# Graph network on one core: six gathered columns of destination rows issued by SyncE instead of GpSimd

**Profiler page.** One profiled execution on the slowest core, in us unless ns is written; L12 is line 12 of the kernel. 1 busy time (PEld: TensorE's weight loads), 2 busy tenths in 40 slices (PEclk: granted clock), 3 DMA queues, 4 the chain that ended last, 5 costly groups with the idle time before them and its releaser, 6 DMA issues.

```text
span 1306.2 us, 11442 instructions
## 1 busy us (share of the span) xinstructions
PE 525.4 (40%) x2415; PEld 395.6 (30%) x2415; DVE 744.5 (57%) x1695; ACT 306.9 (23%) x580; POOL 953.3 (73%) x994
## 2 busy tenths in 40 slices
PE   1465554445555556233231312332220467455500
PEld 1243332223333233222221212222220466445500
DVE  6665444545544567777777766777665555433420
ACT  0142222222222222222222221222221222112100
POOL 6777777777777775477767775777777777777775
PEclk9997776777777776666656556666665555555555
DMA  1211111111111110122222221222211000000000
GB/s 30 52 14 20 13 20 20 20 20 20 20 20 20 20 20 22 48 85 87 87 86 80 87 57 46 74 73 73 73 44 43 14 12 12 11 11 11 11 11 8
DMA packets 44549, 48.88 MB, mean 37 GB/s; under 512 B 21097, under 2 KB 41200, under 8 KB 44528
## 3 DMA queue, kind: packets, MB, share of 16 engines
q0 software_dynamic: 31488, 15.74, 7.9%
q1 hardware_dynamic: 12880, 32.82, 7.0%
q10 hardware_dynamic: 160, 0.10, 0.0%
HBM read 26.52 MB, written 22.52 MB: 38 GB/s over the span
## 4 chain that ended last, share of the span: by engine, by line
POOL 59%; issue 23%; PE 5%; DMA 5%; DVE 5%; SPq 1%; ACT 1%; POOLq 0%; DVEq 0%; ACTq 0%
POOL x_ring L492 23%; POOL y_ring L492 23%; POOL out_dram L573 12%; DMA y_ring<-y_by_slot,si_ring 2%; PE bank L783 2%; DMA brow<-in_L_gnn_b_dram 2%; SPq L392 1%; PE bank L654 1%; DVE sc_in L1296 1%; PE bank L661 1%; PE bank L773 1%; DVE bank L1272 1%; DMA y_by_slot<-j_y,j_i 0%; DVE sc_out L1208 0%; PE bank L647 0%
## 5 line engine op out<-in xcount | busy, mean ns | idle before, releaser
L492 POOL DMA_INDIRECT y_ring<-y_by_slot,si_ring x392 | 370.1, 944 | 128.8 <-issue 126.4
L573 POOL DMA_INDIRECT out_dram<-o_ring,di_ring x196 | 192.6, 983 | 61.3 <-issue 60.4
L492 POOL DMA_INDIRECT x_ring<-in_x_dram,si_ring x196 | 193.2, 986 | 59.7 <-issue 59.4
L492 POOL DMA_INDIRECT x_ring<-in_x_dram,di_ring x196 | 191.9, 979 | 60.6 <-issue 60.3
L1195 DVE SCALAR_TENSOR_TENSOR hits<-bank,src,place 128x196 f32<-128x196 f32 x196 | 74.8, 419 | 209.7 <-PE bank L620 204.9
L737 PE MATMUL bank<-ident,x1d 128*128 128x128 f32 x196 | 43.4, 377 | 256.4 <-DVE x1d L1283 256.4
L737 PEld LDWEIGHTS bank<-ident,x1d 128*128 128x128 f32 x196 | 34.7, 200 | 259.8 <-issue 243.9
L783 PE MATMUL bank<-wf,ZT 128*128 128x32 f32 x392 | 87.9, 392 | 27.8 <-ACT ZT L1025 27.8
L783 PEld LDWEIGHTS bank<-wf,ZT 128*128 128x128 f32 x392 | 88.1, 332 | 33.3 <-ACT ZT L1025 33.3
L639 PE MATMUL bank<-ident,x_ring 128*128 128x128 f32 x98 | 26.8, 416 | 174.2 <-DMA x_ring<-in_x_dram,si_ring 165.0
L753 PEld LDWEIGHTS bank<-wd,x1T 128*128 128x128 f32 x392 | 79.9, 281 | 3.9
(11 more groups left out here) (264 smaller groups left out, 1278.5 us busy)
## 6 DMA issues: line engine op xcount, KB each, us to landing
xin<-in_x_dram SPq DMA_DIRECT2D x13, 960.0 KB
out_dram<-od SPq DMA_DIRECT2D x13, 960.0 KB
y_ring<-y_by_slot,si_ring POOLq DMA_INDIRECT x392
y_by_slot<-T SPq DMA_DIRECT2D x27, 224.0 KB, 2.0
x_ring<-in_x_dram,di_ring POOLq DMA_INDIRECT x196, 2.4
x_ring<-in_x_dram,si_ring POOLq DMA_INDIRECT x196, 2.4
out_dram<-o_ring,di_ring POOLq DMA_INDIRECT x196, 2.1
brow<-in_L_gnn_b_dram SPq DMA_DIRECT2D x1, 192.0 KB
```

The costliest lines, as they stand in the source:

```text
L492: nc.gpsimd.indirect_dma_start(out=ring, out_offset=None, in_=table, in_offset=bass.IndirectOffsetOnAxis(ap=idx[:, s, k:k + 1], axis=0)).t ...
L573: nc.gpsimd.indirect_dma_start(out=out[:, :], out_offset=bass.IndirectOffsetOnAxis(ap=di_ring[:, s, k:k + 1], axis=0), in_=o_ring[:, s, k, ...
```

**Old kernel.**

| what | value |
|---|---|
| median of 3 runs | 1306.51 us (1302.88 to 1309.0) |
| the profiled execution | 1307.98 us, span 1306.2 us |
| mean granted TensorE clock | 0.647 |
| busy: GpSimd, VectorE, TensorE, ScalarE | 73%, 57%, 40%, 23% of the span |
| indirect transfers of GpSimd | 196 + 196 (x), 392 (y), 196 (scatter) |
| chain that ended last | GpSimd 59%, issue 23%, TensorE 5%, DMA 5%, VectorE 5% |
| first y gather, behind the message stage | 535.70 us |

**Task.**

```python
# x: 100000 x 32, src, dst: 25000 edges, dst sorted
x_j, x_i = x[src], x[dst]
h = relu(concat([x_i, x_j - x_i]) @ W1 + b1); h = relu(h @ W2 + b2); h = relu(h @ W3 + b3)
m = h @ W4 + b4
x = layernorm(x + segment_sum(m, dst) / maximum(count(dst), 1))
# the second layer: Chebyshev convolution over the same edges
Tx1 = prop(x); Tx2 = 2 * prop(Tx1) - x      # prop gathers v[src], weighs, sums by dst
x = layernorm(x + relu(x @ W[0] + Tx1 @ W[1] + Tx2 @ W[2] + b))
```

**Patch.** The destination gathers of six columns leave GpSimd: the last column (13) of chunks 3, 5, 7, 9 and 11, and column 7 of chunk 13. SyncE fetches the node numbers of such a column to one partition, loads them into registers 32 at a time, and issues one transfer of 128 bytes for each of the 128 rows, into a side buffer (cz, free in this stage). ScalarE copies the column from there into x_ring at the start of its chunk. The first pair of chunks is written out ahead of the loops of GpSimd and TensorE. SyncE's loop over the y1 stores is written out too: column i, then the stores of chunks 2i and 2i + 1.

```diff
+        FAR = [(2 * i + 3, C - 1) for i in range(LOOPS - 2)] + [(LAST, E0[1] - 1)]
+        NF = len(FAR)
+        far_i = y_ring[0:1, :, :, :].rearrange("p a n f -> p (a n f)").bitcast(I32)
+        far_x = cz[:, 0:NF, :]
...
+            sp.wait_ge(v_row, 2)
+                for i, (c, k) in enumerate(FAR):
+                    t = c * C + k
+                    sp.dma_start(far_i[0:1, i * P:(i + 1) * P], dst_row[:, t:t + 1]).then_inc(s_fari, 16)
             sp.dma_start(xin[:, :, :], x_d[:, 0:R, :]).then_inc(s_xin, 16)
...
-            with sp.Fori(0, LAST) as c:
+            def store_y1(c):
                 need(sp, v_y1, c + 1)
-                sp.dma_start(y1_st[:, bass.ds(c * C, C), :], T1[:, bass.ds(c * C, C), :]).then_inc(s_y1, 16)
+                sp.dma_start(y1_st[:, c * C:(c + 1) * C, :], T1[:, c * C:(c + 1) * C, :]).then_inc(s_y1, 16)
+            def far_rows(i):
+                for b in range(P // 32):
+                    _, nodes = nc.values_load_multi_w_load_instructions(
+                        far_i[0:1, i * P + b * 32:i * P + (b + 1) * 32], engines=[mybir.EngineType.SP], min_val=0,
+                        max_val=N - 1, skip_runtime_bounds_check_because="clamped to the last node")
+                    for q, node in enumerate(nodes):
+                        p = b * 32 + q
+                        sp.dma_start(far_x[p:p + 1, i, :], x[bass.ds(node, 1), :]).then_inc(s_farx, 16)
+                sp.wait_ge(s_farx, (i + 1) * (16 * P))
+            sp.wait_ge(s_fari, 16 * NF)
+            for i in range(NF):
+                far_rows(i)
+                store_y1(i * 2)
+                store_y1(i * 2 + 1)
+            store_y1(LAST - 1)
...
-            def x_chunk(c, s, end=False):
+            def x_chunk(c, s, end=False, far=None):
...
-                    rows(s, x_ring[:, s, k, 0:D], x[:, :], di_ring, k, done)
+                    if far is None or k != FAR[far][1]:
+                        rows(s, x_ring[:, s, k, 0:D], x[:, :], di_ring, k, done)
                     rows(s, x_ring[:, s, k, D:2 * D], x[:, :], si_ring, k, done)
-            with pool.Fori(0, LOOPS - 1) as i:
+            x_chunk(0, 0)
+            x_chunk(1, 1)
+            with pool.Fori(1, LOOPS - 1) as i:
                 x_chunk(i * 2, 0)
-                x_chunk(i * 2 + 1, 1)
+                x_chunk(i * 2 + 1, 1, far=0)
             x_chunk(LAST - 1, 0)
-            x_chunk(LAST, 1, end=True)
+            x_chunk(LAST, 1, end=True, far=NF - 1)
...
+                if s == 1 and v == 1 and far:          # TensorE, second part of an odd chunk
+                    pe.wait_ge(a_farx, i)
...
+            def far_column(i, c, k):                   # ScalarE
+                act.wait_ge(s_farx, (i + 1) * (16 * P))
+                need(act, a_xd, c - 1)
+                nc.scalar.copy(x_ring[:, 1, k, 0:D], far_x[:, bass.ds(i, 1), :].rearrange("p n f -> p (n f)")).then_inc(
+                    a_farx, 1)
...
                 look(c + 1, 0, 1 - s)                  # ScalarE's chunk_A
+                if far:
+                    far_column(i - 1, c, FAR[0][1])
                 x_T(c, 0)
```

More of the change, by code:

```diff
@@ L238, in build @@
         s_sc = [sem(f"s_sc{i}") for i in range(2)]
+        s_fari = sem("s_fari")
+        s_farx = sem("s_farx")
+        a_farx = sem("a_farx")
         s_y1 = sem("s_y1")
@@ L333, in build, with odd_landed, end_landed @@
         a_fsq = sem("a_fsq")
+        def odd_landed(i, v):
+            return i * (64 * PAIRS[v] - 16 * v) + 64 * PAIRS[v]
+        def end_landed(v):
+            return odd_landed(LOOPS - 2, v) + 64 * ENDS[v] - 16 * (1 - v)
         def need(eng, s, n):
@@ L416, in _ @@
                bc.rearrange("(o r f) -> o r f", o=1, r=1).broadcast_to([BROWS, 512 // D, D]))
+            sp.wait_ge(v_row, 2)
+            with nc.allow_non_contiguous_dma(reason="the rows of one column, one after the other"):
+                for i, (c, k) in enumerate(FAR):
+                    t = c * C + k
+                    sp.dma_start(far_i[0:1, i * P:(i + 1) * P], dst_row[:, t:t + 1]).then_inc(s_fari, 16)
             sp.dma_start(xin[:, :, :], x_d[:, 0:R, :]).then_inc(s_xin, 16)
@@ L535, in _ @@
                         pool.wait_ge(s_gx[0][v], LOOPS * (64 * PAIRS[v]))
-                        pool.wait_ge(s_gx[1][v], (LOOPS - 1) * (64 * PAIRS[v]) + 64 * ENDS[v])
+                        pool.wait_ge(s_gx[1][v], end_landed(v))
                     pool.wait_ge(s_gend, 64 * ENDS[2])
@@ L622, in look_D, with mlp_T @@
                 ins.then_inc(t_dq, 1)
-            def mlp_T(i, c, v, s):
-                pe.wait_ge(s_gx[s][v], (i + 1) * (64 * PAIRS[v]))
+            def mlp_T(i, c, v, s, far=False):
+                pe.wait_ge(s_gx[s][v], odd_landed(i, v) if s else (i + 1) * (64 * PAIRS[v]))
+                if s == 1 and v == 1 and far:
+                    pe.wait_ge(a_farx, i)
                 turn_x(c, v, s, 2 * v * PAIRS[0], PAIRS[v])
@@ L629, in mlp_T_end @@
                 if j < 2:
-                    pe.wait_ge(s_gx[1][j], (LOOPS - 1) * (64 * PAIRS[j]) + 64 * ENDS[j])
+                    pe.wait_ge(s_gx[1][j], end_landed(j))
+                    pe.wait_ge(a_farx, NF)
                 else:
@@ L686, in look, with chunk_A @@
                     look_D(c, j - 1, s)
-            def chunk_A(i, c, s):
+            def chunk_A(i, c, s, far=False):
                 look(c + 1, 0, 1 - s)
@@ L696, in chunk_A @@
                 mlp_2(c, 0)
-                mlp_T(i, c, 1, s)
+                mlp_T(i, c, 1, s, far)
                 look(c + 1, 3, 1 - s)
@@ L712, in _ @@
             pe.wait_ge(v_wts, 1)
-            with pe.Fori(0, LOOPS - 1) as i:
+            chunk_A(0, 0, 0)
+            chunk_A(0, 1, 1)
+            with pe.Fori(1, LOOPS - 1) as i:
                 chunk_A(i, i * 2, 0)
-                chunk_A(i, i * 2 + 1, 1)
+                chunk_A(i, i * 2 + 1, 1, far=True)
             chunk_A(LOOPS - 1, 2 * LOOPS - 2, 0)
@@ L864, in keep_sums, with keep_x @@
                                sc_out[:, :, 1:C + 1].rearrange("p f t -> p t f")).then_inc(a_S, 1)
-            def keep_x(c, s):
+            def far_column(i, c, k):
[3 more added lines that the diff above has]
+                    a_farx, 1)
+            def keep_x(c, s, i=0, far=False):
+                if far:
+                    act.wait_ge(a_farx, i)
                 nc.scalar.copy(X1[:, bass.ds(c * C, C), :], x_ring[:, s, :, 0:D]).then_inc(a_xd, 1)
@@ L873, in lay_out, with chunk_A @@
                 nc.scalar.copy(si_ring[:, s, :], src_row[:, bass.ds(c * C, C)]).then_inc(a_idx, 1)
-            def chunk_A(c, s, after=True, ahead=True):
+            def chunk_A(c, s, after=True, ahead=True, i=0, far=False):
                 look(c + 1, 0, 1 - s)
+                if far:
+                    far_column(i - 1, c, FAR[0][1])
                 x_T(c, 0)
@@ L886, in chunk_A @@
                     lay_out(c + 2, s)
-                keep_x(c, s)
+                keep_x(c, s, i, far)
                 look(c + 1, 3, 1 - s)
@@ L912, in _ @@
                 chunk_A(i * 2, 0)
-                chunk_A(i * 2 + 1, 1)
+                chunk_A(i * 2 + 1, 1, i=i, far=True)
             chunk_A(2 * LOOPS - 2, 0, ahead=False)
@@ L925, in deviate_end @@
                                      bias=epsc[:, 0:1]).then_inc(a_sd, 1)
+            far_column(NF - 1, LAST, FAR[-1][1])
+            act.wait_ge(a_farx, NF)
             for j in range(NE):
```

**After the run.** Slower: a run takes 5.2% more time than it did.

The changed kernel takes 1373.17 us in the median of 6 runs (1372.05 to 1374.85), the kernel before 1307.03 us beside it. The ratio is 1.0524, 95% interval 1.0501 to 1.0547: 66 us slower.

The account below looks back on a forecast made before the run. GpSimd set the pace before; SyncE's row issue, in a loop with the y1 stores, was expected to bound the message stage: 1306.5 + 55 (five rounds of 81 us for 70) - 5 = 1356 us, between 1298 and 1435.

Parts of the forecast that it names:

- The cause: SyncE in the message stage: row issue too slow for the loop through the y1 stores, 1356 us; slower given 0.70.
- The gain if never late: GpSimd, message stage: six gathers fewer at 1.25 us each save 7.5 us, giving 1299 us if no column is late.
- The cost of a row: SyncE's issue of one-row transfers: 0.46 us a row, an estimate, so 59 us a column.
- The case in which register work and loads overlap the issue: On SyncE: a row costs at most 0.33 us, every column is in time, 1299 us; faster given 0.24.
- The loop: Message stage, first copy to store 20 us, issue 59 us, landing 2 us: 81 us in place of 70.
- Five such rounds: Message stage: five passes of 81 us in place of 70 add 55 us.
- the head start of the first column: Start of the message stage: together with the missing gathers it gives back a few us, 5 us in the sum.
- the prediction's own bad case: SyncE's issue at 0.6 us a row: some 90 us worse than the forecast 1356 us.
- The limit for a row: SyncE, chunk 9's y1 store to the last chunk's first copy: 44 us, or 0.33 us a row after 2 us landing.

**Why the prediction was right, and where its sum was off.**

**The cause.** The prediction said that the kernel would be slower because SyncE issues the 128 rows of a column too slowly for a loop in which each column waits for the y1 stores ahead of it and these wait for the column before. This is the main cause of the 66 us, and it was shown: with nothing changed but SyncE's order, all six columns ahead of the first store, the kernel took 1298.8 us, 0.6% faster than before (ratio 0.992 to 0.996), against 1373.2 us. With the rows issued in the changed order but read by nobody, GpSimd gathering all columns itself, it took 1307.1 us, so the transfers cost nothing that can be seen by themselves (ratio 0.998 to 1.001).

**The gain if never late.** Forecast: 7.5 us for six gathers, 1299 us in all. The kernel with the columns ahead took 1298.8 us, 8.3 us less than the one in which GpSimd gathered all columns.

**The cost of a row.** Forecast 0.46 us, from a smallest transfer of 0.25 us with 0.05 us behind it, two register instructions, and a guess for the load. Measured 0.486 us: 225 ns for the transfer, 37 and 29 for the register instructions, about 0.13 us between instructions and 66 ns as a row's share of a load. That is 62.2 us a column in place of 59. The case in which register work and loads overlap the issue, with 0.33 us a row at most, did not occur: each load of 32 registers took 2.12 us between two blocks of rows. The Trainium skill, page "DMA: Bandwidth & Descriptors", section "Issuing engines are not separate DMA queues", says of starting transfers on several engines that it only saves the sequencer's time to initiate them, "which is usually small relative to the DMA itself". The trace agrees for one transfer of 128 bytes, 0.225 us of issue against 1.3 us from issue to landing, and disagrees for a column of them: the transfers overlap and their issues do not, so the issue takes 62.2 us and the landing adds 1.3 us.

**The loop.** Forecast 20 + 59 + 2 = 81 us; measured 83 us, of 18.8 us from the landed column to the store, 62.2 us of issue, 1.3 us of landing and half a us for the store. When the wait was moved behind the chunk's first half the round fell to 78.6 us and the kernel to 1356.3 us, so this work is in the loop indeed.

**The step that was mis-sized** is the last part of the sum: "Five such rounds add 55 us, the head start of the first column and the missing gathers give a few back". That is 50 us net, and 66 us were measured. Between the two traces the first copy of the last chunk moved by 64.6 us:

```profile
494.87 0.37 SPq L444 DMA_DIRECT2D y_by_slot<-T  x1
...
560.40 0.58 ACT L875 COPY xT<-bank 128x512 f32<-128x512 f32 x1 [1.46 <-PE bank L682]
```

Four full rounds gave 4 x (83.1 - 71.8) = 45 us: the pair of chunks took 71.8 us before, not 70, as the forecast had used the median of a gather, 0.945 us, and the mean is 0.98. The fifth is not a round of 70 us. From the store of chunk 9's y1 (451.54 us) to the last chunk's first copy (495.84 us) there had been only 44.3 us, a figure the prediction itself had read and then not used in the sum; after the change it was 65.5 us, so this piece alone gave 21 us and not 11. And what was to come back did not: the head start is 1.9 us, and gathers taken from GpSimd give nothing where the stage waits for SyncE. So 45.2 + 21.2 - 1.9 = 64.5 us, 14 us more than the net 50 of the forecast. The rest, 1.6 us, came between that copy and the first y gather.

**The range.** Its upper end, 1435 us, does not hold the prediction's own bad case: 0.6 us a row, 90 us above 1356, is 1446 us. The measured row was far from it.

**The limit for a row.** The prediction put it at 0.33 us a row, for the last chunk. With a quarter of each column's rows taken from fixed places in one transfer, 0.37 us a row in the mean, the last column was still 7.6 us late and the kernel took 1306.5 us, as before the change. So 0.37 us is too slow; taking the 7.6 us from this column's 47.1 us leaves 0.31 us a row, an estimate that agrees with the 0.33. No run was made at that cost.

**What to carry to other kernels.**

When work is handed to an idle in-order queue, its busy time is not the question but what stands ahead of it in that queue: here the queue's 374 us of issue (six columns of some 62 us) fitted easily into a stage of 500 us, and a store ahead of each piece that depended on the piece before made a loop of 83 us out of it. Write down that loop as a sum (work to the store, issue, landing) and hold it against the shortest interval it must fit, not the mean one. If the loop is too long, first try to reorder: stores that nobody reads yet can wait behind transfers that somebody needs.

**What the runs showed of the hardware.**

- A load of 32 registers from one partition took 2.12 us on SyncE (2.06 to 2.37 over 24 of them), 66 ns a register.
- A transfer of one row costs the issuing queue more than half of what a large one does: 225 ns against 327 ns for a fixed transfer of 32 rows and 0.36 us for a whole y1 chunk of 224 KB. Thirty-two rows one by one, with the load of their registers, took 15.6 us. It is the number of transfers that fills the queue.
- TensorE's granted clock moved between its two levels within one round. The windows of the kernel after (window, length, busy us and instructions of each engine, clock, DMA share, GB/s) show the work of one round and the wait behind it:

```profile
227.00:245.00 18.00, 15.31 (x77) 9.36 (x77) 12.99 (x52) 9.01 (x22) 13.73 (x15) 0.88 0.11 26
245.00:309.00 64.00, 21.18 (x91) 12.36 (x89) 22.43 (x91) 9.65 (x23) 48.81 (x50) 0.61 0.09 17
```

TensorE was busy 15.3 of 18 us at a mean clock of 0.88 of full speed, after 20 us of waiting, and 21.2 of 64 us at 0.61. In shorter windows the level after the wait is the lower one, 1.2 GHz (0.50 from 227 to 231 us, with TensorE busy for 3.4 of 4 us). It is the higher one, 2.4 GHz, from 231 to 243 us, and the lower one again from 247 to 251 us although TensorE was busy for nearly all of it. The kernel before had a mean of 0.73 over its steady stretch from 140 to 300 us.

- The clock at the end of a stage can hide or add several microseconds: of 7.6 us that the last column came late with 96 of its rows issued one by one, 5.3 us were won back by a granted clock of 0.92 where the kernel with all columns ahead had 0.51.
